# A recurrent mixer, attention and experts on eight cores: five prefix blocks in rounded passes, splits moved, and a mixer, its normed output and keys by pairs of tiles

## The chip, the cores and the metric

The kernel runs on the eight cores of one Trainium2 chip. The metric is device time in microseconds of the slowest core for one launch. Each core runs the same program on its own data and talks to no other.

## The reference

The input x has 8 sequences of 1024 steps and 128 channels. Two blocks follow each other.

1. A linear recurrent unit: u = x W_in + b (real part, imaginary part and skip), h[t] = lambda h[t-1] + gamma u[t] with a complex lambda per channel, out = Re(h) W_mid0 - Im(h) W_mid1 + o. A mixer follows, y = gelu(out w1) w2 + out, then a layer norm, and x1 = layernorm(x + y).
2. A transformer block in which the eight sequences attend to each other at each step: layer norm, queries, keys and values (16 heads of 8, 4 key heads), causal softmax over the eight, projection, residual, layer norm, router with the two best of 8 experts (128 to 256 to 128, gelu), residual. Last, layernorm(x1 + block).

All is float32.

## The kernel before

**Work split.** A core owns 128 consecutive steps of all 8 sequences: 8 tiles of 128 x 128, in two halves of 4 tiles (q = 0, 1; 512 columns). The state that the earlier cores' steps leave behind isn't received but computed again: `xprev` holds for each half 7 blocks of 128 earlier steps (zeros where there are none), and the prefix sum is a matmul of each block with a table of powers of lambda, real and imaginary (`table`, transposed by TensorE and copied to `tableT` by ScalarE in `copy_table`, L821). `prefix(q, j)` (L1019) is two matmuls of 512 columns for block j; each float32 matmul stands as two instructions in the trace.

**Two kinds of matmul.** Plain float32 matmuls keep full precision. The first expert layers use rounded passes (type F32R): an operand is split into a rounded high part and a low part (the rest), and three passes, high x low, low x high and high x high, are summed (`expert_in`, L1137). The high part of the expert weights is made by ScalarE (`round_ew1`, L928), the low part by VectorE (`split_ew1`, L674).

**Stages on VectorE** (order written by hand, L754 to L815): the tables; `rotate_in` for both halves (products of the input projection with phases, L486); `enter_bias`; `enter(q)` (L525: takes the prefix sum into the first step of `drive`, eight custom operations, and needs ScalarE's negated weights, `neg_ready`); `scan(q)` (L539: two scans and four products); `split_ew1` stood between the halves; then for each half `stats_y`, `centre_y`, `add_y`, `stats_z`; then attention of half 0, with parts of half 1 and of the second norm between; routing (`top_logit`, `gate`), and the accumulation of the experts' outputs.

**POOL** (L364 to L390): `sum_drive(0)` and `sum_drive(1)` (two 512-wide operations each), `sum_xb` (x plus a bias, 1024 wide), the powers for the inverse deviations (`rstd_y`, `rstd_xh`, `rstd_x1`, 1 us each, L312) with small shifts, and its share of the attention products (`POOL_S`), the residuals and adds of the experts.

**ScalarE** (L934 to L995): the table copies, the negated weights, `round_ew1`, then for each half `evac_out` (L829: out with two different biases, `outT` and `outT2`) and `gelu_mixer` (L834); an ACT table load; `normalise_xh(q)` (L883), `evac_ln(q)` (L838: the transposed normed input with scale and bias), `evac_qkv(q)` (L842), `exp_scores`, `copy_h2`, `evac_l2`, and then `gelu_expert(q, e)` with `tanh_gates(0)` (L904) between experts 0 and 1 and `weigh(q, e)` behind later ones.

**TensorE** (L1179 to L1237): the input projections, the tables' transposes between the blocks of `prefix(0, j)`, `prefix(1, j)`, then `mix_skip(0)`, four `mix(0, k)`, `mix_skip(1)`, `mlp_in(0)`, `mlp_skip(0)`, `mlp_out(0)`, `mix(1, k)` and the same for half 1. `keep_warm` are matmuls whose result nobody uses. Then `transpose_xh`, `project_qkv`, `expert_biases`, attention's projections, and the experts: `expert_in(q, e + 1)` ahead of `expert_out(q, e)`. `expert_in(0, 2)` overwrites the bank that `gelu_expert(0, 1)` reads and waits for it (L1145); `expert_out(0, 1)` waits for `top_logit(0)` (L1164).

**DMAs** are all issued by SP, in order: small vectors, input weights, x transposed, `xprev` of half 0, the rest of the input weights, mixer weights, x, `xprev` of half 1, attention weights, ew1, ew2.

**Banks.** The partial sums have two times four banks of 512 columns, `bank[q][0..3]`. The table transposes use `bank[1][0]` and `bank[1][1]` in turn, which `prefix(1, j)` then takes.

Of the kernel before, what the change touches and what calls it, by code (L numbers as in the profile page):

```python
# [17 lines left out]
P = 128  # L18
# [30 lines left out]
def build(nc, vecs_d, win_d, xT_d, xprev_d, mixw_d, x_d, attw_d, ew1_d, ew2_d, out_d):  # L49
    with ExitStack() as ctx:  # L50
# [5 lines left out]


# [33 lines left out]
        l2_low = sb("l2_low", P, 2, HT, dtype=F32R)  # L91
        x_in = sb("x_in", P, NS, D)
# [5 lines left out]
        outT2 = sb("outT2", P, 2, HT)  # L98
        z = sb("z", P, NS, D)
# [61 lines left out]
        table_done, table_ps, tableT_done = sem("table_done"), sem("table_ps"), sem("tableT_done")  # L161
        weighed_done, added = sem("weighed_done"), sem("added")
# [41 lines left out]

        def by_seq(a):
            return a.rearrange("p (s t) -> p s t", s=HALF)
# [15 lines left out]
        def h_bank(q, e, f):  # L222
            return bank[q][2 + f if q == 0 and e == 0 else f]

# [35 lines left out]

        @block.sync
        def _(sp):
# [9 lines left out]
            for j in range(NCH):  # L272
                sp.dma_start(xprev[:, 1, j, :], xprev_d[1, j]).then_inc(xprev_loaded[1][j], 16)
            sp.dma_start(attw[:], attw_d).then_inc(att_loaded, 16)
            sp.dma_start(ew1[:], ew1_d).then_inc(ew1_loaded, 16)
# [7 lines left out]
        def _(pool):  # L283
# [16 lines left out]
            def sum_drive(q):  # L300
                pool.wait_ge(rot_done, q + 1)
                r = [by_seq(rot[:, q, n, :]) for n in range(4)]
                g.tensor_tensor(drive[:, q, 0], r[0], r[1], ALU.add)  # L303
                g.tensor_tensor(drive[:, q, 1], r[2], r[3], ALU.subtract).then_inc(drive_done, 1)


            def sum_xb():
                pool.wait_ge(x_loaded, 16)
# [84 lines left out]
        def _(dve):  # L393
# [405 lines left out]
            for s in (7, 4, 5, 6):  # L799
                values_sum(1, s)  # L800
# [489 lines left out]
```

## Time and profile before

| what | us |
|---|---|
| median of 3 runs | 144.76 (144.55 to 156.9) |
| the profiled execution | 144.55 |
| its span, core 3, the slowest | 142.6 |
| spans of the eight cores | 141.0 to 142.6 |
| TensorE busy | 123.8 (87%) |
| VectorE busy | 103.5 (73%) |
| ScalarE busy | 64.8 (45%) |
| POOL busy | 51.5 (36%) |

The span runs from the first to the last instruction of a core; the time of the execution holds 1.9 us more around it. A line of the time line gives the start, the busy time, engine and line, operation, tiles, shape and number of instructions; in brackets stand the idle time ahead and what ended it. A matmul's recorded time holds its pipeline, so the distance between starts is its cost.

### The profile page before, as it was taken

Reading aid. Unit: us, or ns where it says so; the run is one execution under the profiler, and the core shown is the slowest. Engines: PE = TensorE matmul, PEld = TensorE weight load, DVE = VectorE, ACT = ScalarE, POOL = GpSimd, SP = SyncE. Lnnn points to the kernel's source line nnn. Section 1 sums busy time; section 2 is a strip of 40 time slices with the busy share of each in tenths; the row PEclk is TensorE's granted clock in tenths of the full one; section 3 lists DMA queues with packets and bytes.
Section 4 is the critical chain, followed back from the end, with each engine's and each line's share of the span. In section 5 each row is a group of like instructions: output and inputs, shape, how many; then the busy total and the mean of one; then the engine's idle time right before and its main releaser. Section 6 shows DMA issues by size and latency. Waiting matters only on the chain. (4 is left out here: it accounts for less than half of the span.)

```text
span 142.6 us, 2045 instructions; the slowest of 8 cores (141.0 to 142.6 us)
## 1 busy us (share of the span) xinstructions
PE 123.8 (87%) x646; PEld 90.5 (63%) x646; DVE 103.5 (73%) x356; ACT 64.8 (45%) x141; POOL 51.5 (36%) x58
## 2 busy tenths in 40 slices
PE   0099999999999979596989999999999999999910
PEld 0044544444444728394779799999787999999900
DVE  2899999089989996998999989934178981014492
ACT  4004212840002228577654776646973466664300
POOL 7000007930000024454996069933810073330032
PEclk9999999999999999999999999999999999999995
DMA  4979999700000000000000000000000011000002
GB/s 61 249 273 335 301 316 337 299 14 5 0 0 0 0 0 2 0 0 0 5 2 0 0 0 5 0 0 0 2 0 7 0 37 37 0 5 0 0 0 74
DMA packets 4186, 8.43 MB, mean 59 GB/s; under 512 B 464, under 2 KB 1616, under 8 KB 3920
## 3 DMA queue, kind: packets, MB, share of 16 engines
q1 hardware_dynamic: 4176, 8.31, 18.6%
q8 instruction: 5, 0.08, 0.2%
q14 instruction: 5, 0.04, 0.1%
HBM read 7.78 MB, written 0.52 MB: 58 GB/s over the span
## 5 line engine op out<-in xcount | busy, mean ns | idle before, releaser
L1167 PEld LDWEIGHTS rest<-ew,xprev 128*128 128x128 f32 x240 | 28.9, 192 | 1.7 <-issue 0.7
L1167 PE MATMUL rest<-ew,xprev 128*128 128x128 f32 x240 | 29.3, 275 | 0.3 <-ACT post L917 0.3
L1023 PE MATMUL sums<-xprev,tableT 128*128 128x512 f32 x56 | 25.1, 594 | 0.0
L926 ACT ACTIVATE xprev<-sums,hidden_bias 128x512 f32<-128x512 f32 x30 | 20.0, 700 | 8.6 <-PE sums L1149 8.6
L717 DVE SCALAR_TENSOR_TENSOR z<-rest,gates,z 128x128 f32<-128x128 f32 x28 | 8.0, 343 | 17.2 <-PE rest L1167 13.9
L314 POOL TENSOR_TENSOR rs<-var_eps,minus_half 128x4 f32<-128x4 f32 x8 | 8.1, 1012 | 28.7 <-DVE var_eps L565 28.7
L1023 PEld LDWEIGHTS sums<-xprev,tableT 128*128 128x128 f32 x56 | 10.2, 190 | 10.6 <-issue 10.5
L342 POOL TENSOR_TENSOR z<-z,post 128x512 f32<-128x512 f32 x8 | 10.2, 1272 | 9.8 <-ACT post L917 9.5
L1147 PE MATMUL sums<-l_high,ew_low 128*128 128x512 f32 x30 | 13.1, 438 | 0.0
L1005 PE MATMUL rest<-xT,win 128*128 128x512 f32 x8 | 6.6, 1007 | 7.2 <-DMA xT<-xT_dram 7.2
L1149 PE MATMUL sums<-l_high,ew_high 128*128 128x512 f32 x30 | 11.8, 394 | 0.0
L1148 PE MATMUL sums<-l_low,ew_high 128*128 128x512 f32 x30 | 11.7, 390 | 0.0
L362 POOL TENSOR_TENSOR rs<-var_eps,minus_half 128x2 f32<-128x2 f32 (+1 forms) x5 | 3.4, 681 | 21.7 <-DVE var_eps L575 21.7
L533 DVE CUSTOM_DVE_ANT_0 post<-sums,win,drive 128x256 f32<-128x256 f32 x16 | 7.6, 544 | 4.4 <-PE sums L1023 4.4
L917 ACT ACTIVATE post<-rest,gates 128x128 f32<-128x128 f32 x32 | 9.1, 373 | 3.7 <-PE rest L1167 3.7
L1154 PE MATMUL sums<-ew_high 128*128 128x512 f32 x28 | 10.8, 450 | 0.0
L831 ACT ACTIVATE table<-rest,derived 128x512 f32<-128x512 f32 x2 | 1.4, 687 | 20.0 <-PE rest L1039 20.0
L259 POOL TENSOR_TENSOR prod<-post,vx 128x128 f32<-128x128 f32 (+4 forms) x5 | 7.6, 1555 | 7.7 <-DVE post L637 7.7
L303 POOL TENSOR_TENSOR drive<-prod 128x512 f32<-128x512 f32 x2 | 2.6, 1292 | 19.3 <-DVE prod L493 19.3
L1005 PEld LDWEIGHTS rest<-xT,win 128*128 128x128 f32 x8 | 2.5, 330 | 10.3 <-issue 10.3
L249 POOL TENSOR_TENSOR prod<-qk 128x128 f32<-128x128 f32 (+4 forms) x5 | 7.5, 1528 | 0.0
L823 ACT ACTIVATE tableT<-sums 128x256 f32<-128x256 f32 x7 | 2.7, 384 | 10.5 <-PE sums L1015 10.5
(208 smaller groups left out, 243.7 us busy)
## 6 DMA issues: line engine op xcount, KB each, us to landing
xprev<-xprev_dram SPq DMA_DIRECT2D x14, 256.0 KB, 8.8
ew<-ew_dram SPq DMA_DIRECT2D x2, 1024.0 KB, 15.3
xT<-xT_dram SPq DMA_DIRECT2D x2, 256.0 KB, 5.7
x_in<-x_dram SPq DMA_DIRECT2D x1, 512.0 KB, 9.7
mixw<-mixw_dram SPq DMA_DIRECT2D x1, 384.0 KB, 8.7
out<-z SPq DMA_DIRECT2D x3, 128.0 KB, 1.8
win<-win_dram SPq DMA_DIRECT2D x1, 192.0 KB, 7.3
attw<-attw_dram SPq DMA_DIRECT2D x1, 164.0 KB, 11.6
```

The costliest lines, as they stand in the source:

```text
L314: g.tensor_tensor(rs[:, n, half(q)], var[:, half(q)], minus_half[:], ALU.pow).then_inc(rstd_sem, 1)
L342: g.tensor_tensor(res[:, half(q), :], res[:, half(q), :], by_seq(weighed[:, q, e % 2, :]), ALU.add).then_inc(added, 1)
L717: return v.scalar_tensor_tensor(res[:, n, :], moe_bank(q, e, n)[:, cols(n)], gates[:, n, e:e + 1], res[:, n, :], ALU.mult, ALU.add)
L917: last = a.activation(weighed[:, q, e % 2, cols(n)], bank[q][2 + e % 2][:, cols(n)], ACT.Copy, scale=gates[:, n, e:e + 1])
L926: a.activation(hT[:, q, e % 2, f, :], h_bank(q, e, f), ACT.Gelu_apprx_tanh, bias=hidden_bias[:, m:m + 1]).then_inc(hT_done, 1)
L1005: t.matmul(u_bank[q][part], win[:, part, :], xT[:, q, :], start=True, stop=True).then_inc(u_ps, 1)
L1023: last = t.matmul(bank[q][part], tableT[:, j, part, :], xprev[:, q, j, :], start=(j == 0), stop=(j == NCH - 1))
L1147: t.matmul(bank[q][f], wl, l2_high[:, q, :], start=True, stop=False)
L1148: t.matmul(bank[q][f], wh, l2_low[:, q, :], start=False, stop=False)
L1149: t.matmul(bank[q][f], wh, l2_high[:, q, :], start=False, stop=True).then_inc(h_ps, 1)
L1154: t.matmul(bk, ew1_high[:, 0, 0:P], ew1_high[:, 0:2, :], start=True, stop=True)
L1167: last = t.matmul(moe_bank(q, e, n)[:, cols(n)], hT[:, q, e % 2, f, cols(n)], ew2[:, e, f, :], start=(f == 0), stop=(f == NF - 1))
```

## The change

- Blocks 2 to 6 of the second half are no longer two float32 matmuls each but `prefix_by_parts(j)`: two times three rounded passes. ScalarE rounds the table (`round_table`, from the bank, right behind `copy_table`) and the block (`round_x`). VectorE makes the tables' low parts (`split_tables`), POOL the blocks' (`split_x`, in place over `xprev`). The new tiles lie over others that are free at that time (`rounded_view`).
- `sum_drive(1)` is VectorE's now. POOL splits blocks 2 and 3 ahead of `sum_drive(0)`, and 4 to 6 behind VectorE's `sum_drive(1)`; `sum_xb` waits for the first part of the split of ew1.
- `split_ew1` is cut in two: experts 0 to 2 where it stood, experts 3 to 7 behind `copy_l2T(0)`, ahead of `softmax(1)`. ScalarE's rounding of ew1 stands ahead of the negated weights.
- `xprev` of half 1 and ew1 are loaded earlier.
- The second half's `evac_out`, `gelu_mixer` and `mlp_in` go by pairs of tiles, in both halves the statistics of y, the normed input's transposes and `evac_ln`; `project_qkv` waits by pairs. y and the normed input of a pair lie in other banks (`y_bank`, `ln_bank`, `z_bank`).
- POOL's `rstd_y(1)` moves ahead of `rstd_x1(0)`; the value sums of tiles 4 and 5 move ahead of VectorE's `values_products(1)`; one `keep_warm` matmul of six is left out.

```diff
+        tableT_low = rounded_view("tableT_low", P, NCH, 2, P)
         table = sb("table", P, NCH, 2, P)
         tableT = sb("tableT", P, NCH, 2, D)
+        tableT_high = sb("tableT_high", P, NCH, 2, D, dtype=F32R)
...
+        x_low = rounded_view("x_low", P, 2, NCH, HT)[:, 1]
         xprev = sb("xprev", P, 2, NCH, HT)
+        x_high = rounded_view("x_high", P, NCH, HT)
...
+        def sum_drive(engine, q):
+            r = [by_seq(rot[:, q, n, :]) for n in range(4)]
+            engine.tensor_tensor(drive[:, q, 0], r[0], r[1], ALU.add)
+            engine.tensor_tensor(drive[:, q, 1], r[2], r[3], ALU.subtract).then_inc(drive_done, 1)
...
+            for j in range(NCH):
+                sp.dma_start(xprev[:, 1, j, :], xprev_d[1, j]).then_inc(xprev_loaded[1][j], 16)
             sp.dma_start(win[:, 2:5, :], win_d[:, 2:5, :]).then_inc(wrest_loaded, 16)
+            sp.dma_start(ew1[:], ew1_d).then_inc(ew1_loaded, 16)
             sp.dma_start(mixw[:], mixw_d).then_inc(mix_loaded, 16)
             sp.dma_start(x_in[:], x_d).then_inc(x_loaded, 16)
...
+            def split_x(j):
+                pool.wait_ge(x_high_done, j - 1)
+                g.tensor_tensor(x_low[:, j, :], xprev[:, 1, j, :], x_high[:, j, :].bitcast(F32), ALU.subtract).then_inc(x_low_done, 1)
             def sum_xb():
+                pool.wait_ge(ew1_low_done, 1)
...
-            sum_drive(0)
-            sum_drive(1)
+            pool.wait_ge(bias_ready, 1)
+            split_x(2)
+            split_x(3)
+            pool.wait_ge(rot_done, 1)
+            sum_drive(g, 0)
+            pool.wait_ge(drive_done, 2)
+            for j in range(4, NCH):
+                split_x(j)
             sum_xb()
             rstd_y(0)
             rstd_xh(0)
+            rstd_y(1)
             rstd_x1(0)
-            rstd_y(1)
             rstd_xh(1)
...
+            def split_tables(first, last):
+                dve.wait_ge(table_high_done, last - 2)
+                j = slice(first, last)
+                v.tensor_tensor(tableT_low[:, j], tableT[:, j], tableT_high[:, j].bitcast(F32), ALU.subtract).then_inc(table_low_done, 1)
...
             enter_bias(0)
+            split_tables(2, NCH - 1)
+            split_tables(NCH - 1, NCH)
+            dve.wait_ge(rot_done, 2)
+            sum_drive(v, 1)
             enter(0)
             scan(0)
             enter_bias(1)
-            split_ew1()
+            split_ew1(0, 3)
             enter(1)
...
             copy_l2T(0)
+            split_ew1(3, NE)
             softmax(1)
             top_logit(0)
             gate(0)
+            values_sum(1, 4)
+            values_sum(1, 5)
             values_products(1)
-            for s in (7, 4, 5, 6):
-                values_sum(1, s)
+            values_sum(1, 7)
+            values_sum(1, 6)
...
+            def round_table(j):
+                a.activation(tableT_high[:, j].rearrange("p m d -> p (m d)"), table_bank[j % 2][:, 0:2 * P], ACT.Copy).then_inc(table_high_done, 1)
+            def round_x(j):
+                act.wait_ge(xprev_loaded[1][j], 16)
+                a.activation(x_high[:, j, :], xprev[:, 1, j, :], ACT.Copy).then_inc(x_high_done, 1)
...
+                for c in ([slice(0, HT)] if q == 0 else [pair_cols(0), pair_cols(1)]):
+                    a.activation(outT[:, q, c], bank[q][2][:, c], ACT.Identity, bias=bo).then_inc(outT_done, 1)
...
             for j in range(NCH):
                 copy_table(j)
+                if j >= 2:
+                    round_table(j)
+                    round_x(j)
+            act.wait_ge(ew1_loaded, 16)
+            a.activation(ew1_high[:], ew1[:], ACT.Copy, scale=vec("l2w")).then_inc(ew1_high_done, 1)
             act.wait_ge(wrest_loaded, 16)
             a.activation(win[:, 5, :], win[:, 3, :], ACT.Copy, scale=-1.0).then_inc(neg_ready, 1)
...
+            def prefix_by_parts(j):
+                pe.wait_ge(x_low_done, j - 1)
+                pe.wait_ge(table_high_done, NCH - 2)
+                pe.wait_ge(table_low_done, 2 if j == NCH - 1 else 1)
+                for part in range(2):
+                    th, tl = tableT_high[:, j, part, :], tableT_low[:, j, part, :]
+                    t.matmul(bank[1][part], th, x_low[:, j, :], start=False, stop=False)
+                    t.matmul(bank[1][part], tl, x_high[:, j, :], start=False, stop=False)
+                    last = t.matmul(bank[1][part], th, x_high[:, j, :], start=False, stop=(j == NCH - 1))
...
+                if q == 0:
+                    pe.wait_ge(ew1_low_done, 1 if e < 3 else 2)
...
             for j in range(NCH):
-                prefix(1, j)
+                if j < 2:
+                    prefix(1, j)
+                else:
+                    prefix_by_parts(j)
...
-            keep_warm(bank[0][3], 6)
+            keep_warm(bank[0][3], 5)
```

## Rows read from the trace of the kernel before

**Rows 1.** The page's chain that ended last, by line.
```profile
PE rest L1167 11%; PE sums L1147 3%; PE sums L1149 3%; PE sums L1148 3%; DVE z L717 1%; PE rest L1117 1%; ACT post L917 1%; PE sums L1167 1%; DVE st L570 1%; POOLq L50 1%; DVE l_low L667 1%; ACT xprev L926 0%; DVE xprev L672 0%; POOL rs L362 0%; DVE moments L573 0%
```
**Rows 2.** Stretches: length; busy PE, PEld, DVE, ACT, POOL; granted clock; DMA share; GB/s.
```profile
62.00:80.00 18.00, 15.90 (x102) 13.34 (x101) 17.14 (x37) 11.39 (x29) 13.16 (x13) 1.00 0.00 1
```
**Rows 3.** Time line of TensorE, 25 to 56 us: start, busy, line.
```profile
25.27 15.62 PE L1023 MATMUL sums<-xprev,tableT 128*128 128x512 f32 x36
40.72 1.02 PE L1031 MATMUL rest<-xT,win 128*128 128x512 f32 x2
...
53.29 1.13 PE L1046 MATMUL rest<-table,mixw 128*128 128x512 f32 x2 [0.78 <-ACT table L831]
...
55.20 1.16 PE L1058 MATMUL sums<-mixw,post 128*128 128x128 f32 x8
```
**Rows 4.** Time line of VectorE, 29 to 87 us.
```profile
29.01 0.54 DVE L533 CUSTOM_DVE_ANT_0 post<-sums,win,drive 128x256 f32<-128x256 f32 x1 [3.86 <-PE sums L1023]
...
32.87 1.22 DVE L543 TENSOR_TENSOR_SCAN state<-decay,drive 128x512 f32<-128x512 f32 x1
...
38.00 2.35 DVE L676 SCALAR_TENSOR_TENSOR ew_low<-ew,vecs,ew_high 128x2048 fp32r<-128x2048 f32 x1
40.92 0.54 DVE L533 CUSTOM_DVE_ANT_0 post<-sums,win,drive 128x256 f32<-128x256 f32 x1 [0.57 <-PE sums L1023]
...
49.71 0.88 DVE L552 BATCH_NORM_STATS2 st<-sums 128x6 f32<-128x128 f32 x4
...
56.39 0.89 DVE L552 BATCH_NORM_STATS2 st<-sums 128x6 f32<-128x128 f32 x4 [1.18 <-PE sums L1058]
...
59.08 1.14 DVE L592 SCALAR_TENSOR_TENSOR z<-z,rs,x_in 128x128 f32<-128x128 f32 x4 [0.15 <-DVE z L584]
...
61.98 1.19 DVE L249 TENSOR_TENSOR prod<-qk 128x384 f32<-128x384 f32 x2
...
86.97 3.12 DVE L259 TENSOR_TENSOR prod<-post,vx 128x1024 f32<-128x1024 f32 x1
```
**Rows 5.** Time line of ScalarE, 25 to 84 us.
```profile
25.47 0.38 ACT L823 ACTIVATE tableT<-sums 128x256 f32<-128x256 f32 x1 [1.55 <-PE sums L1015]
...
27.77 1.99 ACT L930 ACTIVATE ew_high<-ew,vecs 128x2048 fp32r<-128x2048 f32 x1
...
52.55 0.69 ACT L831 ACTIVATE table<-rest,derived 128x512 f32<-128x512 f32 x1 [4.68 <-PE rest L1039]
...
54.46 0.69 ACT L836 ACTIVATE post<-rest,vecs 128x512 f32<-128x512 f32 x1 [0.64 <-PE rest L1046]
...
56.68 1.65 ACT L881 ACTIVATE drive<-z,shifts,rs 128x128 f32<-128x128 f32 x4
59.08 0.78 ACT L840 ACTIVATE state<-sums,vecs 128x512 f32<-128x512 f32 x1 [0.75 <-PE sums L1063]
...
83.81 0.18 ACT L907 ACTIVATE sums<-sums 128x32 f32<-128x32 f32 x1 [0.50 <-DVE sums L686]
```
**Rows 6.** Time line of TensorE in the experts, rounded passes of `expert_in(0, 2)`.
```profile
85.60 0.48 PE L1147 MATMUL sums<-l_high,ew_low 128*128 128x512 f32 x1
85.92 0.39 PE L1148 MATMUL sums<-l_low,ew_high 128*128 128x512 f32 x1
...
86.84 0.40 PE L1149 MATMUL sums<-l_high,ew_high 128*128 128x512 f32 x1
```
**Rows 7.** DMA rate in the 40 equal slices of the span.
```profile
GB/s 61 249 273 335 301 316 337 299 14 5 0 0 0 0 0 2 0 0 0 5 2 0 0 0 5 0 0 0 2 0 7 0 37 37 0 5 0 0 0 74
```
**Rows 8.** Time line of POOL.
```profile
22.39 1.30 POOL L303 TENSOR_TENSOR drive<-prod 128x512 f32<-128x512 f32 x1 [19.26 <-DVE prod L493]
...
56.38 0.20 POOL L319 TENSOR_TENSOR shifts<-minus_mean,rs 128x4 f32<-128x4 f32 x1
...
61.97 1.01 POOL L314 TENSOR_TENSOR rs<-var_eps,minus_half 128x4 f32<-128x4 f32 x1 [2.98 <-DVE var_eps L565]
...
88.95 2.27 POOL L335 TENSOR_TENSOR z<-x_in,drive 128x512 f32<-128x512 f32 x1
```

More of the change, by code:

```diff
@@ L55, in sem, with rounded_view @@
             return ctx.enter_context(nc.semaphore(name))
+        def rounded_view(name, *shape):
+            with nc.sbuf_tensor(name, list(shape), F32R) as view:
+                return view
         vecs = sb("vecs", P, NVEC)
@@ L203, in cols, with pair_cols @@
             return slice(n % HALF * P, n % HALF * P + P)
+        def pair_cols(pair):
+            return slice(2 * P * pair, 2 * P * pair + 2 * P)
         def by_seq(a):
@@ L223, in h_bank, with y_bank, ln_bank, z_bank @@
             return bank[q][2 + f if q == 0 and e == 0 else f]
+        def y_bank(n):
+            return bank[n // HALF][n % HALF // 2][:, cols(n)]
+        def ln_bank(q, pair):
+            return bank[q][1 - pair][:, pair_cols(pair)]
+        def z_bank(q, pair):
+            return bank[q][3] if q == 0 or pair == 0 else bank[0][3]
         def proj_bank(q, n):
@@ L577, in stats_y @@
             def stats_y(q):
-                dve.wait_ge(y_ps, q + 1)
-                stats(lambda n: bank[q][0][:, cols(n)], 0, q, varA)
+                for n in tiles(q):
+                    dve.wait_ge(y_ps, n // 2 + 1)
+                    last = v.bn_stats(st[:, 0, n, :], y_bank(n))
+                link(last)
+                finish_stats(0, q, varA)
             def centre_y(q):
@@ L583, in centre_y @@
                 for n in tiles(q):
[L584 removed]
+                    last = v.scalar_tensor_tensor(z[:, n, :], y_bank(n), moments[:, 0, n, 0:1], mixw[:, 4, :], ALU.subtract, ALU.mult)
                 last.then_inc(centred, 1)
@@ L1043, in mlp_in @@
             def mlp_in(q):
-                pe.wait_ge(outT_done, 2 * q + 1)
                 pe.wait_ge(rot_done, 2 - q)
-                t.matmul(bank[q][3], mixw[:, 2, :], outT[:, q, :], start=True, stop=True).then_inc(z_ps, 1)
+                if q == 0:
+                    pe.wait_ge(outT_done, 1)
+                    t.matmul(bank[0][3], mixw[:, 2, :], outT[:, 0, :], start=True, stop=True).then_inc(z_ps, 1)
+                    return
+                for pair in range(2):
+                    pe.wait_ge(outT_done, 3 + pair)
+                    t.matmul(z_bank(1, pair)[:, pair_cols(pair)], mixw[:, 2, :], outT[:, 1, pair_cols(pair)], start=True, stop=True).then_inc(z_ps, 1)
             def mlp_skip(q):
-                pe.wait_ge(outT_done, 2 * q + 2)
+                pe.wait_ge(outT_done, 5 if q else 2)
                 pe.wait_ge(entered, q + 1)
                 for n in tiles(q):
-                    t.matmul(bank[q][0][:, cols(n)], outT2[:, q, cols(n)], idn, start=(n == HALF * q), stop=False)
+                    t.matmul(y_bank(n), outT2[:, q, cols(n)], idn, start=(n % 2 == 0), stop=False)
             def mlp_out(q):
-                pe.wait_ge(gT_done, q + 1)
                 for n in tiles(q):
-                    last = t.matmul(bank[q][0][:, cols(n)], gT[:, q, cols(n)], mixw[:, 3, :], start=False, stop=(n == HALF * q + HALF - 1))
-                last.then_inc(y_ps, 1)
+                    pe.wait_ge(gT_done, 2 + n % HALF // 2 if q else 1)
+                    last = t.matmul(y_bank(n), gT[:, q, cols(n)], mixw[:, 3, :], start=False, stop=(n % 2 == 1))
+                    if n % 2:
+                        last.then_inc(y_ps, 1)
             def transposes(bk, src, q):
@@ L1066, in transpose_xh @@
             def transpose_xh(q):
-                pe.wait_ge(xh_done, q + 1)
-                transposes(bank[q][1], xh, q).then_inc(xhT_ps, 1)
+                for n in tiles(q):
+                    pair = n % HALF // 2
+                    pe.wait_ge(xh_done, 2 * q + pair + 1)
+                    last = t.transpose(ln_bank(q, pair)[:, P * (n % 2):P * (n % 2) + P], xh[:, q, cols(n)], idn)
+                    if n % 2:
+                        last.then_inc(xhT_ps, 1)
             def project_qkv(q):
-                pe.wait_ge(lnT_done, q + 1)
                 pe.wait_ge(att_loaded, 16)
                 for m in range(2):
+                    pe.wait_ge(lnT_done, 2 * q + m + 1)
                     for k in range(2):
```

52 lines of the change are left out of this document (27 added, 25 removed).

## The prediction

> **What bounds the kernel now.** I read the chain of waits first. Its shares are TensorE lines: the expert matmuls of L1167 and the rounded passes L1147 to L1149, then the tail on VectorE [rows 1]. So the end is the start of the experts plus TensorE's unbroken work plus the tail, and an edit ahead of the experts is worth what it moves their start. The table of stretches says what sets that start: from 62 to 80 us VectorE is busy 17.14 of 18 us, at a granted TensorE clock of 1.00 (its 2.4 GHz level) [rows 2]; TensorE's 15.9 us there are partly matmuls that fill time. So the attention of the first half hangs on VectorE from its first product at 61.98 [rows 4]. What sets that moment lies still earlier, and the time lines of the engines give it. TensorE runs the prefix sums without a gap from 25.27 to 40.72 [rows 3]; VectorE waited 3.86 us for the first half's sum, entered, scanned and split expert weights until 40.35 [rows 4]. From there a chain TensorE, ScalarE, VectorE, POOL runs through the second mixer and the first keys to 61.98.
>
> **The rounded passes.** 18 full-precision matmuls of 512 columns (two instructions each) take 25.27 to 40.72: 0.859 us each [rows 3]. The second half's 14 therefore start at 28.7. Ten of them (blocks 2 to 6, two parts) are replaced by 30 rounded passes, three for each. The experts already use such triples, with weights changing each time: 85.92 to 86.84 is four passes in 0.92, so 0.23 each, and the first after full-precision work 0.32 [rows 6]. New: 0.32 + 29 x 0.232 = 7.05 against 8.59, so **1.54 us less**; enter(1) starts at 39.38 instead of 40.92. Bounds: 0.23 and 0.32 per pass (6.9 to 9.6 us, a gain of 1.7 down to a loss of 1.0). I take 0.232, since the rows are the same pattern.
>
> Are the operands there in time? Each step, with its cover:
> - DMAs. All of the second half's blocks now go ahead of the remaining input weights, ew1, the mixer weights and x. The row of DMA rates has slices of 3.565 us; its sums are 3.27 MB at 14.3 us and 4.35 MB at 17.8 [rows 7]. Block 2 of the second half ends at 3.27 MB, block 6 at 4.3. ScalarE copied its last table at 25.47 after 1.55 idle, one in 1.94 us [rows 5], so table 2 at 17.7: it wants block 2 at 18.3 and one more every 1.94. With an estimated 2 us for the last packets, 2 us are over. ew1 comes at 5.5 MB (21.5 us) and is wanted at 26.6. SP's queue has no other waits, and moving the small loads costs nothing: the mixer's and x are wanted after 28 and 38 us.
> - ScalarE. Five table copies (pitch 0.28) and five 512-wide roundings (0.6) go between copies that it used to wait for 1.55 us each [rows 5]: 0.9 in 1.55, no loss. After the last copy at 25.47 come 0.28 + 0.28 + 0.6, then ew1's rounding (1.99) and the negated weights: ready near 28.8 instead of 26.0. VectorE wants them at 29.01. The cover is 0.2 us; a miss of some tenths is still caught, since VectorE then has 0.4 us free before the second sum.
> - POOL. No row shows POOL writing the rounded type. Its nearest are 1.30 for a 512-wide sum and 2.27 for one that was held up [rows 8]; VectorE's rate would be 0.7. I take 1.30, the same width and operands. Two go before sum_drive(0), the second once its block is rounded at 20.9, so to 22.2; sum_drive(0) starts at 22.39 as before. The other three run from 28.1 to 31.9. TensorE wants the first at 32.1 and the last at 37.8.
> - VectorE. Tables (1280 wide) by ew1's rate, 2.35 for 2048 [rows 4]: 1.47. sum_drive(1): two 512-wide operations, about 1.3. Together 2.8 in 3.86 idle, so enter(0) stays at 29.01. Then scan(0) to 38.0, ew1's first three experts 0.93 instead of 2.35, ready at 38.95; enter(1) starts with the sum at 39.4. So nothing takes the place of the removed time. sum_xb is moved behind this split, to 39 to 41.4; it is wanted only behind stats_y(0), 48.2.
>
> Through mixer 0 and mix(1) TensorE has no gap, and VectorE's scan(1) ends 1.5 earlier too (stats_y(0) at 48.2 instead of 49.71 [rows 4]). So the second evacuation starts at 51.01 instead of 52.55 [rows 5].
>
> **Pairs in the second mixer.** Before, from the evacuation (52.55) to VectorE's first statistics (56.39) 3.84 us passed, with 0.69 for the first evacuation, two matmul groups of 0.94 at the end, and 0.89 for four statistics after them [rows 3, 4 and 5]. The evacuation by pairs makes mlp_in's first half wait 0.38 (the 256-wide copy) instead of 0.69, which saves 0.31; mlp_skip then starts right behind it, for another 0.1. Gelu began 1.17 after mlp_in [rows 3, 5]; with half the columns that is 0.74, and its second pair still ends 0.25 ahead of mlp_out. The statistics of tiles 4 and 5 now run under the matmuls of 6 and 7, which saves 0.45. Sum **0.86** (bounds: 0.45 if the extra instruction on ScalarE delays outT2, 1.0). All told 1.54 + 0.86 = 2.40. rstd_y(1) thus starts at 55.58 rather than 57.98 (add_y(1)'s 59.08 [rows 4] less 1.01 for the power and 0.1). For that it now stands ahead of rstd_x1(0), whose result ScalarE wants only behind evac_ln(1). add_y(1) starts at 56.68, and the statistics of z are ready at 59.5.
>
> **Keys by pairs.** normalise_xh(0) was held by ScalarE's table load (56.68) [rows 5]; POOL's shift was ready at 56.58 [rows 8], 1.54 earlier now, so it is the later one: 55.04. From 56.68 to the product at 61.98 passed 5.30. By pairs the transposes start after two of the four tiles that took 1.65 (-0.82), and the projection after a 256-wide copy in place of 0.78 (-0.34) [rows 5]: 4.15, so 59.2. Both arrivals nearly meet, as before: VectorE's first product starts at 59.58 instead of 61.98. **The start of attention moves 2.4 us.** One filling matmul of six is dropped; those left end before the transposes are wanted (55.4 against 55.9).
>
> POOL's rstd_x1(0) now runs from 56.6 to 57.6, just when add_y(1), with two SBUF inputs, wants to start. The rows: POOL's power started at 61.97 and VectorE's product with two SBUF inputs at 61.98, and the product took its usual 0.6 each, 1.19 for two [rows 4, 8]. The Trainium skill, "SBUF — State Buffer", section "SBUF: two separate sides", says that POOL and VectorE hold the shared pair for a whole instruction and the other fully blocks. By that rule add_y(1) would wait 0.9. The trace shows such blocking elsewhere: a 1024-wide product of 3.12 beside POOL's, and POOL's next add of 2.27 where 1.30 is its usual [rows 4, 8]. For the power the row decides: no wait, and 142.6 by it against 143.5 by the rule.
>
> **What is given back.** The other five experts of the split (1280 wide: 1.45) now stand on VectorE between copy_l2T(0) and softmax(1), in the stretch that is full. Their place is behind what the first expert matmuls need, so TensorE starts the experts 2.4 earlier. But top_logit(0) is 1.45 late against them, and ScalarE's tanh, which waits for it (0.50 us already, [rows 5]), stands ahead of gelu_expert(0,1). In the old time frame: tanh 85.26, gelu's first half 85.36 to 86.05 (0.1 behind it, 0.69 long as at 54.46); TensorE wants its bank at 85.60 [rows 6]. **Stall 0.45 to 0.5.** Gates are 1.45 late; weigh(0,0) then starts at 88.5, ends 0.6 before its bank is wanted. The moved value sums (0.7 + 0.9) fill VectorE until POOL's products end, and the product then costs about 1.1 instead of 3.12 [rows 4]; the attention output of half two stays where it was (94), and TensorE asks at 95.7.
>
> **Sum**, against the profiled execution (144.55, span 142.6): -2.4 + 0.48 = -1.92, so **142.6** (span 140.7), 1.3% less. The median shown, 144.76, is 0.2 above that execution; against it the forecast is 1.5% less.
>
> **Rivals.**
> 1. TensorE does not stall at tanh, and the pairs give up to half a microsecond more: 2.4 to 2.9 off, 141.9. For it: the tanh's lateness is 1.45 against a cover that I read as 0.97, and each has some tenths of play. Against: the order on ScalarE is fixed. Chance 0.2.
> 2. POOL's power holds up add_y(1) for its rest, 0.9, as POOL's products held the 3.12 one; VectorE's first product is at 60.5, the time 143.5. Against: the 1.19 beside the power [rows 4, 8]. Chance 0.1. (This is the rule that the Trainium skill gives on the page cited above.)
> 3. The middle is half absorbed: the keys by pairs gain nothing (ScalarE's extra fixed costs eat them), so the first product is at 55.04 + 5.30 = 60.35 and the time 143.4; with the same in the mixer 143.8. For: evacuation, gelu and copies are more instructions on ScalarE. Chance 0.13.
> 4. Slower: POOL's three subtractions run into scan(0). They must be over by 32.87 [rows 4]; they start at 28.1, so the point is 1.6 each. At 2.27 each, with the biases made at 19.6, sum_drive(0) ends at 26.8, enter(0) starts at 29.7 and ends at 33.5, POOL works until 36.5, and 3 us of that fall on scan(0), whose operations read two SBUF tiles and would queue as the 3.12 did. enter(1) then starts at 29.7 + 9.0 + 3.0 + 0.9 = 42.6 instead of 40.92: 144.55 + 1.7 - 0.86 + 0.48 = 145.9. For: no row shows POOL writing the rounded type. Against: width and operands are those of the 1.30. Chance 0.05.
> 5. Passes cost 0.32 each, as after a change of kind: 30 x 0.32 = 9.6, +1.0 instead of -1.54: 145.2. The point is 0.30. Against: [rows 6]. Chance 0.03.
>
> **Numbers.** The forecast itself has the rest, 0.49. By 2%, about what a measurement of this kernel tells from no change, 141.7 is the border. Faster by more takes half of rival 1 and 0.05 of terms that I have mis-sized: 0.15. Slower by more is the far end of rival 4 and what I have not seen: 0.03. Within 2%: 0.82. The range reaches from below rival 1 (a third of a microsecond for what executions differ) to beyond rival 3: 141.3 to 144.1.
>
> **What would show it.** 30 short passes at 0.23 and VectorE's enter(1) at 39.4 with about 0.4 idle before; enter(0) still at 29.0; POOL's splits at 1.3 and ended by 32; first product at 59.6; add_y(1) without a gap; a gap of half a microsecond on TensorE before expert 2's first pass (83.7), released by a gelu; from there to the end the same work. It is wrong if enter(0) moves, if ScalarE waits for a block of x, or if the gap at expert 2 is missing or above 1 us.

## The result, and the profile after

The changed kernel takes **0.987 of the time before** (95% interval 0.984 to 0.990): 142.76 and 142.81 us against 144.55 to 144.76. The forecast was 142.6, within 2% of before. Executions that a lower TensorE clock lengthened by more than 1.5% are left out of this and every other ratio: three of five of the changed kernel (145.94, 152.65 and 157.5), two of five of the one before (156.6 and 156.9), and three of four of e2 and of e8 below, which have no ratio for that reason. The profiled execution took 142.81, its span is 141.0 on core 3.

The chain that ended last, by line, has the same shape as [rows 1]; the line numbers are those of the changed file.

```profile
PE rest L1257 11%; PE sums L1237 3%; PE sums L1239 3%; PE sums L1238 3%; DVE z L757 1%; PE rest L1205 1%; ACT post L979 1%; PE sums L1257 1%; DVE st L601 1%; POOLq L50 1%; DVE l_low L701 1%; ACT xprev L988 0%; DVE xprev L706 0%; POOL rs L387 0%; DVE moments L604 0%
```

So the change is again read from what moves the start of the experts. The time line of TensorE on core 3, to set beside [rows 3] and [rows 6]:

```profile
24.68 7.03 PE L1089 MATMUL sums<-xprev,tableT 128*128 128x512 f32 x16
31.15 0.80 PE L1099 MATMUL sums<-x_low,tableT_high 128*128 128x512 f32 x1
31.79 0.40 PE L1100 MATMUL sums<-x_high,tableT_low 128*128 128x512 f32 x1
32.02 0.40 PE L1101 MATMUL sums<-x_high,tableT_high 128*128 128x512 f32 x1
...
38.33 0.39 PE L1101 MATMUL sums<-x_high,tableT_high 128*128 128x512 f32 x1
38.56 1.02 PE L1109 MATMUL rest<-xT,win 128*128 128x512 f32 x2
...
51.07 1.10 PE L1129 MATMUL rest<-table,mixw 128*128 128x256 f32 x4 [0.66 <-ACT table L886]
...
52.91 1.06 PE L1141 MATMUL sums<-mixw,post 128*128 128x128 f32 x8
...
62.50 0.44 PE L1154 MATMUL sums<-ident,drive 128*128 128x128 f32 x2 [0.33 <-ACT drive L942]
64.23 2.90 PE L1164 MATMUL rest<-attw,state 128*128 128x192 f32 x8 [1.29 <-ACT state L901]
...
78.19 0.50 PE L1218 MATMUL rest<-l_high,ew_low 128*128 128x512 f32 x1
...
84.20 0.47 PE L1237 MATMUL sums<-l_high,ew_low 128*128 128x512 f32 x1 [0.28 <-ACT xprev L988]
```

Behind the first, the passes stand 0.233 apart, as they should. From the first of the same 18 matmuls to the end of the sums 13.88 us pass (24.68 to 38.56), where [rows 3] have 15.45. The experts' second weights wait for a gelu at 84.20, where [rows 6] had no gap. And at 64.23 stands something new: the eight instructions of the second key projection take 2.90 us; the same eight took 1.54 for the first half at 56.78.

The time line of VectorE, to set beside [rows 4]:

```profile
28.32 0.54 DVE L564 CUSTOM_DVE_ANT_0 post<-sums,win,drive 128x256 f32<-128x256 f32 x1 [0.36 <-PE sums L1089]
...
37.31 1.02 DVE L711 SCALAR_TENSOR_TENSOR ew_low<-ew,vecs,ew_high 128x768 fp32r<-128x768 f32 x1
38.76 0.54 DVE L564 CUSTOM_DVE_ANT_0 post<-sums,win,drive 128x256 f32<-128x256 f32 x1 [0.43 <-PE sums L1101]
...
53.56 0.94 DVE L611 BATCH_NORM_STATS2 st<-sums 128x6 f32<-128x128 f32 x4 [0.51 <-PE sums L1141]
...
56.30 1.14 DVE L626 SCALAR_TENSOR_TENSOR z<-z,rs,x_in 128x128 f32<-128x128 f32 x4
...
59.01 1.16 DVE L271 TENSOR_TENSOR prod<-qk 128x384 f32<-128x384 f32 x2
60.20 1.34 DVE L644 TENSOR_REDUCE scores<-prod 128x48 f32<-128x384 f32 x3
61.84 0.42 DVE L644 TENSOR_REDUCE scores<-prod 128x32 f32<-128x256 f32 x1 [0.30 <-POOL prod L271]
...
79.23 1.54 DVE L711 SCALAR_TENSOR_TENSOR ew_low<-ew,vecs,ew_high 128x1280 fp32r<-128x1280 f32 x1
...
88.02 1.55 DVE L281 TENSOR_TENSOR prod<-post,vx 128x1024 f32<-128x1024 f32 x1
```

ScalarE and POOL, for [rows 5] and [rows 8]:

```profile
50.45 0.84 ACT L886 ACTIVATE table<-rest,derived 128x256 f32<-128x256 f32 x2 [4.68 <-PE rest L1117]
51.18 0.69 ACT L887 ACTIVATE outT<-rest,derived 128x512 f32<-128x512 f32 x1
...
54.53 1.65 ACT L942 ACTIVATE drive<-z,shifts,rs 128x128 f32<-128x128 f32 x4 [0.33 <-POOL shifts L344]
...
83.28 0.18 ACT L969 ACTIVATE sums<-sums 128x32 f32<-128x32 f32 x1 [1.96 <-DVE sums L726]
```
```profile
28.04 3.73 POOL L329 TENSOR_TENSOR x_low<-xprev,x_high 128x512 fp32r<-128x512 f32 x3 [3.08 <-DVE drive L286]
...
59.18 1.24 POOL L339 TENSOR_TENSOR rs<-var_eps,minus_half 128x4 f32<-128x4 f32 x1 [1.69 <-DVE var_eps L596]
```

Core 3 had no wait for a block of x; core 0 had one of 2.17 us for block 2, and one for ew1 (ScalarE of core 0):

```profile
18.84 0.63 ACT L877 ACTIVATE x_high<-xprev 128x512 fp32r<-128x512 f32 x1 [2.17 <-DMA xprev<-xprev_dram]
...
25.98 2.00 ACT L1005 ACTIVATE ew_high<-ew,vecs 128x2048 fp32r<-128x2048 f32 x1 [0.77 <-DMA ew<-ew_dram]
```

**Two cores beside each other.** The starts below are from the time lines. The first table copy stands at 13.2 to 15.0 us on the eight cores before and at 13.2 to 14.4 after, and core 3 was the last both times: 14.98 before and 14.39 after. Before, its first input projection, which waits for x, began at 7.22 against 5.03 on core 6. After, it was 6.71 against 6.58, but the eight projections ahead of the next matmul took 6.4 us against 4.9; why isn't shown. Core 6 copied its first table at 13.19 both times, so its column is free of the start. It isn't free of one other thing: core 6 of the kernel before was the only one on which VectorE's first product and POOL's power stood in each other's way (see e3 and e9); the change brought that to six more cores.

| step | core 3 before, after | core 6 before, after | core 6 moved by |
|---|---|---|---|
| first table copy | 14.98, 14.39 | 13.19, 13.19 | 0 |
| enter(1) | 40.92, 38.76 | 39.30, 37.79 | -1.51 |
| second evacuation | 52.55, 50.45 | 50.93, 49.40 | -1.53 |
| statistics of y, half 1 | 56.39, 53.56 | 54.77, 52.52 | -2.25 |
| first attention product | 61.98, 59.01 | 60.36, 57.97 | -2.39 |
| first value product | 67.76, 65.17 | 66.51, 64.12 | -2.39 |
| first expert matmul | 80.11, 78.19 | 78.87, 76.47 | -2.40 |
| expert 2's first pass | 85.60, 84.20 | 84.35, 82.55 | -1.80 |
| end of the last normalisation | 140.14, 138.75 | 138.80, 137.01 | -1.79 |

On core 6 the sum is the forecast's: 2.4 won, 0.6 given back. Core 3 won 2.97 by the first product, of which 0.59 is its earlier start; then it lost 0.38 up to the first value product and 0.6 more by the statistics of the second norm (74.23 to 72.22 only). These two losses had no place in the prediction. The first of them doesn't show on core 6, which had it before as well. Core 1 also copied its first table at 13.19 both times: it won 2.33 by the first product (60.36 to 58.03) and 1.98 by the first value product (66.15 to 64.17). So on the other cores the change alone is worth some 1.4 us at the end, an estimate from core 6's 1.79 less 0.35.

Core 3's last normalisation ended 1.39 earlier, while the execution became 1.74 shorter. The other 0.35 lie behind it: 0.2 up to the end of the span (2.46 and 2.25 us) and 0.15 outside the span (1.95 and 1.8). The same stretch to the end of the span varies between 2.25 and 2.7 us from core to core, so this is most likely chance.

### The profile page after: what moved, and what is told of

Same layout as the page of the kernel before. It is cut to its first block and busy times, and to the rows that moved or that the text cites. A ratio compares the mean times of both kernels' runs of the same rounds, so it can differ in the third digit from the quotient of the medians.

```text
span 141.0 us, 2098 instructions; the slowest of 8 cores (139.2 to 141.0 us)
## 1 busy us (share of the span) xinstructions
PE 123.2 (87%) x657; PEld 93.9 (67%) x657; DVE 105.6 (75%) x361; ACT 69.7 (49%) x155; POOL 55.6 (39%) x61
## 5 line engine op out<-in xcount | busy, mean ns | idle before, releaser
L1089 PE MATMUL sums<-xprev,tableT 128*128 128x512 f32 x36 | 16.5, 594 | 0.0
L329 POOL TENSOR_TENSOR x_low<-xprev,x_high 128x512 fp32r<-128x512 f32 x5 | 6.2, 1276 | 19.7 <-DVE derived L792 16.6
L1089 PEld LDWEIGHTS sums<-xprev,tableT 128*128 128x128 f32 x36 | 6.4, 190 | 5.9 <-issue 5.7
L886 ACT ACTIVATE table<-rest,derived 128x256 f32<-128x256 f32 (+1 forms) x3 | 1.5, 542 | 17.6 <-PE rest L1117 17.6
L1239 PEld LDWEIGHTS sums<-l_high,ew_high 128*128 128x128 f32 x30 | 5.6, 188 | 1.3
## 6 DMA issues: line engine op xcount, KB each, us to landing
ew<-ew_dram SPq DMA_DIRECT2D x2, 1024.0 KB, 14.4
```

The source lines that it names most:

```text
L1089: last = t.matmul(bank[q][part], tableT[:, j, part, :], xprev[:, q, j, :], start=(j == 0), stop=(j == NCH - 1))
L1239: t.matmul(bank[q][f], wh, l2_high[:, q, :], start=False, stop=True).then_inc(h_ps, 1)
```

## The experiments

For each, the edit against the changed kernel, the expectation on record and what was found. Time ratios are to the kernel before; steps are read on cores that kept a granted clock of 1.00 through the attention. The cuts of code show the main lines of each edit.

**e1: the passes in full precision.**
```diff
             for j in range(NCH):
-                if j < 2:
-                    prefix(1, j)
-                else:
-                    prefix_by_parts(j)
+                prefix(1, j)
```
(and without round_table, round_x, split_x, split_tables and their waits)

> All 14 prefix matmuls of the second half in full precision again, and the roundings and splits that served the parts left out; everything else as in the changed kernel. If the rounded passes are the term that I priced (10 x 0.859 against 30 passes in 7.05 us), the second half's sum is entered 1.5 us later on the core that starts last, and the time is 144.3. On the seven cores where VectorE and not the sum sets enter(1) in the changed kernel, VectorE now has 2 us less work ahead of it, so TensorE sets it: the gap from enter(0) to enter(1) goes from 9.9 back to 11.9 us. Rival: the gain of the first half is owed to the later cut of ew1's split (VectorE's work) and not to the passes: then enter(1) stays within 0.3 us and the time at 142.8.

Ratio 0.997 (0.995 to 1.000), 1.0% or 1.45 us above the changed kernel's. Core 6, tables at 13.19 again:
```profile
39.30 0.54 DVE L558 CUSTOM_DVE_ANT_0 post<-sums,win,drive 128x256 f32<-128x256 f32 x1 [1.29 <-PE sums L1074]
```
enter(1) is at 39.30 where the changed kernel has 37.79, and its last normalisation at 138.59 against 137.01. The second evacuation, which TensorE sets, starts at 51.00 against 49.40. The term is the passes', their roundings and splits included; the cut of ew1's split stayed as in the changed kernel, so it isn't the cause. The gap from enter(0) to enter(1) was 12.0 on seven cores; in the changed kernel it is 9.92 on seven, where VectorE's own work sets enter(1), and 10.4 on core 3.

**e2: ew1 split at once.**
```diff
-            split_ew1(0, 3)
+            split_ew1(0, NE)
...
-            split_ew1(3, NE)
```
(and TensorE waits for the one part)

> ew1's low part for all eight experts is made at once ahead of enter(1), nothing of it between copy_l2T(0) and softmax(1). If the second cut costs a stall of TensorE ahead of expert 2, that stall (first_in to expert 2's first pass: 6.05 us against 5.49 in the kernel before) goes, -0.55. In exchange enter(1) comes 1.46 later where VectorE sets it (seven cores) and 1.1 later on core 3 (0.4 us of cover). Net +0.6 to +0.9: 143.5. Rival: the split fits into VectorE's time ahead of the sum, then the time falls by 0.5 to 142.3.

Core 7 (tables at 13.19): enter(1) 1.33 later, as expected, but the second evacuation only 0.11 later (49.52 against 49.41). TensorE's mixing, which starts with the end of the passes and not with enter(1), had about 1.2 us in hand there. VectorE's own lateness isn't covered: it comes back at the first product (+1.2). From there 0.39 is won, since the power now comes ahead of the product (5.76 us to the first value product for 6.15), so 0.8 are left at the first expert matmul; the stall goes as expected (5.48 from first_in to expert 2). Net on that core +0.07, less than the 0.6 to 0.9 expected, which had no place for the power. This run supports the stall's cause (e5 settles it); the price expected for the early place was too high.

**e3 and e9: who comes first at 58 us.** e3 signals the power's variance ahead of two other small operations; e9 also adds two one-element copies ahead of the product (the second cut).
```diff
+                    v.tensor_scalar(var_eps[:, 4, t], ...).then_inc(varB_first, 1)
...
+            for n in range(2):
+                v.tensor_copy(rt1[:, n, 0:1], moments[:, 1, 0, 0:1])
             scores_products(0)
```


> The variance that POOL's power rstd_xh waits for is made first of the three small operations and signals by itself, so that POOL begins some 0.15 us before VectorE's first product instead of 0.17 after. If two-input operations of VectorE hold up POOL (power 1.24 us instead of 1.01 in the changed kernel), the power is 1.01 again, VectorE doesn't wait 0.30 for POOL's first product, and from the first product to the first value product 5.8 us pass instead of 6.15: the time falls by 0.35 to 142.45. Rival: the power reads its few numbers at its start and holds VectorE up instead, or the later start of the product takes it back: no change within 0.1.

> As e3, and two one-element copies (0.08 us each) ahead of VectorE's first product, so that POOL's power starts ahead of it (in e3 the product was still 0.03 first and the power took 1.39). If the first of the two takes the port, the power is 1.01, the product the usual 1.19 as before, no wait of 0.3 for POOL's product, and from the first product to the first value product 5.78 pass instead of 6.15 to 6.21; against the delay of 0.16 the net gain is 0.2: on an undisturbed core the end moves by that. Rival: it is not the order but something else that the two share: 6.15 stays and the end is 0.16 later.

e3 didn't turn the order: on core 1 the product started at 58.12, the power at 58.15. The power then took 1.39 and ended 0.83 after the first of the two products (0.59 each); in the changed kernel, on the same core, 1.25 and again 0.83. No gain: 6.21 from the first product to the first value product. The whole kernel's ratio, 0.983 (0.978 to 0.987, three executions), is below the changed kernel's 0.987; this step doesn't explain it, and the two intervals overlap. In e9 the order turned. POOL and VectorE of core 1:
```profile
58.22 1.01 POOL L340 TENSOR_TENSOR rs<-var_eps,minus_half 128x4 f32<-128x4 f32 x1 [1.55 <-DVE var_eps L595]
```
```profile
58.19 0.21 DVE L821 COPY rt<-moments 128x1 f32<-128x1 f32 x2
58.31 1.15 DVE L272 TENSOR_TENSOR prod<-qk 128x384 f32<-128x384 f32 x2
59.50 1.67 DVE L646 TENSOR_REDUCE scores<-prod 128x48 f32<-128x384 f32 x4
```
No wait inside the sums, 5.75 on all eight cores, and core 6 ends at 136.76 against 137.01: the 0.2 expected. The whole kernel's ratio, 0.988 (0.984 to 0.991), can't show a quarter of a microsecond.

**e4 and e13: fill ahead of the second key projection**, in the changed kernel and in the one before.
```diff
             transpose_xh(1)
+            keep_warm(bank[0][0], 4)
             project_qkv(1)
```


> Four filling matmuls (0.93 us) between the second half's transposes and its key projection, where TensorE idles 1.29 us. If the low clock of cores 3 and 4 at 63 to 67 us (mean 0.61 and 0.57 over 64 to 68) comes from the idle time there, no core shows it any more, their spans fall from 141.0 and 140.9 to near 139.8 (the others: 139.2 to 139.8), the time from 142.8 to 141.8. Rival: the idle stretches before (0.33 each at the transposes, 1.29) together with those behind decide, or the low clock falls on cores by chance: it then appears in some cores still, here or at another place, and the time stays within 0.3.

> The kernel before with the same four filling matmuls ahead of its second key projection. Its low clock at 64 to 71 us on cores 0, 1, 2 and 4 (ends 139.5 to 140.1 with tables that start at 13.2 to 14.1, against 138.8 on core 6 with 13.2) goes, and with it 0.8 to 1.0 on those cores; cores that start late and have none keep their time. The time 144.2, ratio 0.996. Rival: the low clock there has another cause and stays: ratio 1.00.

The stretches of core 3, first of the changed kernel, then of e4, and last of core 0 of the kernel before (columns as in [rows 2]):
```profile
60.00:64.00 4.00, 2.61 (x17) 1.92 (x15) 3.12 (x8) 2.44 (x7) 3.08 (x6) 0.97 0.01 2
64.00:68.00 4.00, 3.77 (x17) 3.80 (x18) 3.86 (x9) 3.23 (x10) 2.24 (x3) 0.61 0.01 4
```
```profile
60.00:64.00 4.00, 3.40 (x19) 2.40 (x19) 3.08 (x9) 2.58 (x7) 2.94 (x6) 1.00 0.01 2
64.00:68.00 4.00, 3.56 (x21) 3.03 (x21) 3.90 (x8) 3.60 (x9) 2.93 (x3) 1.00 0.02 4
```
```profile
64.00:68.00 4.00, 2.74 (x9) 2.63 (x9) 3.38 (x7) 3.06 (x7) 2.03 (x3) 0.69 0.01 4
68.00:72.00 4.00, 3.31 (x20) 2.81 (x20) 3.97 (x6) 2.35 (x5) 3.38 (x3) 0.89 0.00 0
```
No core of e4 has a low clock in the attention. Ratio 0.983 (0.978 to 0.987). The time fell by less than the 1.0 expected, to 142.1 to 142.6 in most executions, since then the core that starts last sets it: in the profiled execution core 4, tables at 15.46, span 141.5. e13: no core low either, where cores 0, 1, 2 and 4 were before; ratio 0.995 (0.993 to 0.997), 143.7. So both kernels had this loss, on four cores of the profiled execution before and on two after. Set against each other, the two filled kernels give the change the same worth as the two unfilled ones: 0.983 over 0.995 is 0.987.

**e5: the late split in VectorE's gap.**
```diff
-            split_ew1(3, NE)
+            split_ew1(3, 5)
...
             values_sum(1, 6)
+            split_ew1(5, NE)
             stats_h2(1)
```
(and TensorE waits for the third part from expert 5 on)

> Of ew1's second cut only experts 3 and 4 (512 columns, 0.6 us) stay between copy_l2T(0) and softmax(1); experts 5 to 7 are split behind the last value sum of half 1, where VectorE waits for TensorE some 4 us. If the 1.46 us at the old place cost a stall of TensorE because tanh, and behind it gelu 1, come late against a cover of about 0.97, then 0.6 us hide fully: from first_in to expert 2's first pass 5.5 us instead of 6.05, the time -0.55, 142.2. Rival: the stall comes from something else in that stretch (POOL's products, the router's matmuls): it stays at 6.0 and the time at 142.8; or it returns ahead of expert 5, whose low part now comes late: then 3.18 us between experts grow there.

From first_in to expert 2's first pass 5.44 to 5.49 us on all eight cores against 6.01 to 6.09, and from there to the second half's first pass 22.9 as before: nothing returned at expert 5. Core 6 ends at 136.63 although its tables began 0.2 later. Ratio 0.986 (0.979 to 0.993). The stall comes from the split's place.

**e8 and e10: whole halves again**, e8 for the normed input and keys, e10 for the second mixer.
```diff
-                for pair in range(2):
-                    act.wait_ge(xhT_ps, 2 * q + pair + 1)
+                act.wait_ge(xhT_ps, q + 1)
+                a.activation(lnT[:, q, :], bank[q][1], ACT.Identity, bias=vec("l1b"), scale=vec("l1w")).then_inc(lnT_done, 1)
...
-                for c in ([slice(0, HT)] if q == 0 else [pair_cols(0), pair_cols(1)]):
+                for c in [slice(0, HT)]:
```
(e8: also the transposes and the projection by halves; e10: also the first matmul, gelu and the statistics of y)

> Normed input transposed, copied and projected by halves again, all else as changed. The keys then arrive 5.3 us behind normalise_xh(0) instead of 4.15 and VectorE, whose statistics are ready first, waits for them: from the second half's first statistics of y to the first product 5.45 us become about 6.5, the time +1.0 where the power doesn't lose its place to the product, +0.65 if POOL gets the port first again (first product to first value product 5.8 instead of 6.15): 143.4. Rival: the pairs gain nothing since each extra copy costs ScalarE its fixed part: 142.8.

> Second mixer (evacuation, first matmul, gelu, statistics of y) by halves again, all else as changed. If the pairs are worth what the two profiles show (3.84 us from the evacuation to the first statistics against 3.11), they grow back to 3.84, and the first product comes 0.7 later; the shift for normalise_xh(0) is not touched, so the keys stay and VectorE alone is late. The time: +0.7, 143.5. Rival: VectorE is held by its own work on half 0 (stats_z(0) ends just ahead), so less than 0.4.

e8: the first product comes 6.3 to 6.4 after the statistics of y on the six cores at full clock, for 5.45; and POOL's power is first again on six cores, 5.76 for 6.15. Core 3 (tables at 13.19) ends at 137.59 against 137.01 for an equal start: +0.6, as expected. Core 1, with the same start, ended at 142.44: its clock fell earlier and for longer.
```profile
56.00:60.00 4.00, 3.12 (x14) 3.06 (x15) 2.54 (x15) 2.23 (x5) 2.12 (x5) 0.72 0.00 0
60.00:64.00 4.00, 4.00 (x15) 3.52 (x15) 3.41 (x8) 2.19 (x6) 2.59 (x4) 0.50 0.01 2
64.00:68.00 4.00, 3.04 (x13) 2.39 (x12) 3.86 (x8) 1.38 (x3) 1.92 (x2) 0.50 0.00 0
```
e10: from the evacuation to the statistics 3.90 for 3.11, and the first product 0.7 later, as expected. But its ratio is 1.001 (0.997 to 1.005), 2.0 us above the changed kernel, for 0.7 expected. Five of its cores have a low clock, four of them for longer. Core 1:
```profile
64.00:68.00 4.00, 2.94 (x10) 2.97 (x11) 3.38 (x8) 3.18 (x8) 2.00 (x3) 0.50 0.02 4
68.00:72.00 4.00, 3.64 (x17) 3.04 (x16) 3.97 (x6) 1.79 (x4) 3.48 (x2) 0.70 0.00 0
```
So the shift costs 0.7 by itself and the other 1.3 go with the clock; that the shifted gaps brought the clock down is argued, as no run fills this kernel.

**e11 and e12: the three mends together** (e5, e9, e4); e12 also makes the negated weights ahead of ew1's rounding.

> The changed kernel with the ew1 split in VectorE's gap (e5), the product held back behind POOL's power (e9) and four filling matmuls ahead of the second key projection (e4). If the three are separate terms they add: -0.58 and -0.25 on every core, and no core with a low clock at 63 to 67 us, which is worth 1.0 on those that had it. A core that starts its tables at 13.2 us ends at 136.2 instead of 137.0; the time is 141.4, ratio to the kernel before 0.977. Rival: the last core to start sets the time whatever its clock, and the mends of e5 and e9 don't add, since the held product moves the tanh by the same amount: 142.0.

> As e11, and ScalarE makes the negated input weights ahead of ew1's rounding, as in the kernel before. Where enter(0) waits for them (28.3 us on cores 0 and 5 of the changed kernel against 27.88 on others) it begins up to 0.4 earlier; those cores end by so much earlier. The slowest core is one whose tables start late and which TensorE drives, so the time stays within 0.2 of e11. Rival: the wait reaches the slowest core too: -0.4.

e11: ratio **0.976** (0.973 to 0.979), 141.0 to 141.3 in most executions. Core 3 with tables at 13.19 ends at 136.12, for 136.2 expected: the terms add. The clock is 1.00 in the attention on every core (core 3 shown):
```profile
60.00:64.00 4.00, 3.58 (x20) 2.74 (x21) 3.34 (x9) 3.20 (x9) 1.95 (x4) 1.00 0.01 2
64.00:68.00 4.00, 3.35 (x20) 2.33 (x18) 3.97 (x7) 2.69 (x7) 4.00 (x4) 1.00 0.02 4
```
e12: 0.979 (0.976 to 0.982), 141.2 to 141.7; not to be told from e11. Its enter(0) starts between 27.87 and 28.09 on all cores. But no core of e11's profile waited for the negated weights either, so the pair doesn't show what that wait costs; two cores of the changed kernel do (below).

## Why the prediction was right, and where it wasn't

- **Passes: 1.54 predicted.** 13.88 us for 15.45 on core 3's TensorE, so 1.57 (2.16 less the 0.59 of the start), and 1.53 on core 6 by the second evacuation; e1 gives 1.45 by the ratios. POOL's three splits took 3.73 together for 3.8, over at 31.8. Rivals 4 and 5 had no place, nor had 2 and 3, as the next points show.
- **enter(0) stays, and ScalarE doesn't wait for a block of x.** A breach of either was named as a sign of being wrong. On core 3 both held (0.36 us of idle were left of 3.86). The covers were read on the core that starts last. On the cores that start early VectorE's gap before had been 2.2 to 2.9, the added work is 2.8, and enter(0) begins 0.5 later (27.39 to 27.88 on cores 1 and 6). Six cores waited for block 2 of x, 0.15 to 2.17 us: core 0 was ready for it at 16.7 and not at 18.3, and had it at 18.84, with the 2 us of cover gone. Cores 0 and 5 waited 0.8 to 0.9 for ew1, which came at 25.9 where the sums of the rates had 21.5, and with it for the negated weights. These waits reached the first product. Core 0's second evacuation is 0.20 later than core 6's (49.60 against 49.40) for the same first table copy, its product 0.32 (58.29 against 57.97) and its first expert matmul 0.34. On core 5 the evacuation is in time (49.41) and the product 0.22 late. e2 says the same of enter(1): TensorE's mixing covers VectorE's lateness, VectorE's own work doesn't. The time was spared because the slowest core, 3, had none of these waits; that is luck of the start and not the reason given.
- **Mixer by pairs: 0.86.** Measured 0.73 at the first statistics and 0.68 at add_y(1) (2.69 us between the two before, 2.74 after). The step at fault is the evacuation, priced at 0.31 and another 0.1. A 256-wide copy with its bias takes 0.47 us and not the 0.38 of the table's copy, and mlp_in begins 0.62 after the evacuation's start for 0.74 before; up to mlp_out 2.46 us pass for 2.65 (50.45 to 52.91, 52.55 to 55.20), so 0.19 are won for 0.41. From mlp_out to the statistics it is 0.65 for 1.19, 0.54 for the 0.45 predicted.
- **Keys by pairs: 4.15 from normalise_xh(0).** 4.26, and that began at 54.53, 0.33 after the preload and bound by POOL's shift, as said. The first product follows directly behind the statistics, where it had waited 0.17 for the keys; that gave back most of what the mixer lacked. Start of attention: 2.4 predicted, 2.39 and 2.38 measured. e8 and e10 show both pairs needed, 0.6 and 0.7.
- **Power against add_y(1): no wait.** Right; [rows 8]'s reading held. But I looked at this meeting only, and missed the next one, between the same two engines. There the keys, now early, let VectorE go straight from its statistics into the product, ahead of the power, on seven cores of eight. POOL waited and VectorE then waited for POOL: 0.38, a term that the sum lacked. A row of the kernel before would have shown it, on core 6, where both start at 60.36 and the first value product comes 6.15 after the product for 5.8 elsewhere:
```profile
60.36 1.43 POOL L314 TENSOR_TENSOR rs<-var_eps,minus_half 128x4 f32<-128x4 f32 x1 [2.99 <-DVE var_eps L565]
```
  The Trainium skill, "SBUF — State Buffer", section "SBUF: two separate sides", has the one that starts first hold the shared pair for the whole instruction. Where VectorE was first the trace agrees that POOL is held up (1.24 and 1.39 for 1.01). Where the power was first, VectorE's two products took their usual 1.19 and 1.15 us (core 3 before, e9), so there the measurement decides.
- **Stall at expert 2: 0.45 to 0.5.** 0.52 on core 3, 0.60 on core 6, and e5 takes it away. tanh was at 83.28, 1.96 idle in front of it.
- **Value product about 1.1 instead of 3.12.** 1.55 us, from 88.02. POOL's last product was over at 88.46, and the 1.11 us behind that are the forecast's; that the 0.44 ahead of it are a wait is argued from the overlap.
- **Clock.** The prediction had it at 1.00 throughout. It fell to the lower level on cores 3 and 4 at TensorE's idle stretches of 0.33 and 1.29 us; the other six cores idled 1.27 to 1.29 us there too and kept the full clock. The key projection took 2.90 us for 1.54 on the lower level, and with the keys late VectorE's 1024-wide product, beside POOL's, took 2.09 for 1.50. Cost: 0.6 by the second norm's statistics; 0.8 to 1.0 by the end on others (e9: core 2 ends at 137.56, core 6 with the same start at 136.76). There is a dearer form: on one core each of the profiled e2 and e8 the lower level lasted from some 57 to 70 us and cost near 5 us (e8: 142.44 against 137.59), with a mean granted clock of 0.938 and 0.947. The changed kernel's execution of 145.94 has one core at 0.947 with a span of 144.2, so it belongs here; the kernel before has no core near these values in the 47 executions that list its cores. The ratio of 0.987 doesn't contain this loss.

So the total of 142.6 against 142.8 is partly luck: core 3's 0.59 of earlier start and the 0.35 behind its last normalisation, the first chance and the second most likely so, stood against 0.38 and 0.6 that were not foreseen. On core 6 the same steps gave 1.79 for 1.92, with small errors: 0.18 in the mixer, mostly made good by the product that no longer waits for keys, and 0.1 in the stall. But on core 6 product and power had been in each other's way before too; where the change brought that, another 0.38 is missing.

## What to carry to other kernels

Read covers on several cores: on the one that starts last, waits for data are short and gaps of engines with a fixed start are long. When a wait goes, list every pair of engines that will now meet at a port, not only the first, and note who comes first. Work moved off a full stretch should go to where its engine waits for the bound one (e5), and a gap of TensorE that is made denser or moved should be filled before it is timed, as the clock alone can add or hide a microsecond.

## What was not expected of the hardware

- The granted clock fell from the 2.4 to the 1.2 GHz level on some cores only: before on 0, 1, 2 and 4, after on 3 and 4, between 63.7 and 69.8 us, at a gap of about 1.3 us ahead of the second half's keys (after, with one of 0.3 us shortly before it). Cores with the same gaps kept the higher level. With four filling matmuls, 0.93 us, it stayed at 1.00 there on all 32 cores of the profiles of e4, e11, e12 and e13, where 28 of the 72 cores in the nine other profiles fell, between 56 and 72 us. In the 27 comparable executions of these four kernels no core has a mean clock under 0.983; the kernel before goes down to 0.971.
- Over the executions it is other cores each time: the kernel before has cores at a mean of 0.971 to 0.973 in most, in one 1 and 5, in another 0, 1, 2 and 4. The Trainium skill, "TensorE: Matmul & The Clock Gate", section "Part 1: The HAM clock gate", says that the monitor runs freely and so one kernel differs from run to run. The executions agree that it differs; what sets it on a core isn't shown here.
- POOL's power on four numbers per partition takes 1.01 us. When the first of VectorE's two-input products begins 0.03 us before it, it takes 1.39 and ends 0.83 us after that product (e3, core 1). Begun 0.01 us before the product by the trace (core 3 before) or 0.09 (e9), it takes 1.01 and costs VectorE nothing.
- Where no core has a low clock, the slowest is the one that copies its first table last: between 13.18 and 15.46 us in e4, and from there to the last normalisation 123.8 us with little spread (e4: 15.46 to 139.23, 14.25 to 137.92, 13.18 to 137.01).
